# Linear attention with a routed expert layer: block tables computed on partitions, a shorter routing chain, four block classes, result loads from pair 54 and pads by pair 29

### What is the reference?

```python
x = x + attention(layernorm(x))        # 16 heads of 16, chunks of 128 tokens, elu(q) + 1, elu(k) + 1, running state
# experts: 16 of width 128, 4 groups of 4
scores = sigmoid(h @ gate_weight.T)    # h = layernorm(x)
choice = scores + e_bias
group_score = top2(choice in group).sum()
keep the 2 best groups, then the 4 best experts in them (ties: the lower index)
weight = scores[chosen] / scores[chosen].sum()
y = sum over the 4 chosen experts of weight * (silu(h @ gate.T) * (h @ up.T)) @ down.T
x = x + y
```

### Which lines change?

The DVE operations over blocks x experts are replaced by operations with the block number on the partition; a matmul by a matrix of ones on PE (stage tw) turns their per-partition results into the tables. A class of blocks is added (four for three). The routing operations compare with fewer instructions, the orders of all engines are changed, the pads are stored at pairs 14 to 29 (before at pairs 14 to 36), and the result loads are issued from pair 54 on, two for every three pairs.

```diff
-NCLASS = 3
+EARLIEST = 4
+NCLASS = 4
...
     "vector": {
...
-        "last": ["sl1", "su1", "at0", "ss0", "po3p", "cnt0", "gN0p", "sl2", "su2", "ss1", "at1", "fst0", "po0", "fst1", "sl3",
-                 "fst2", "r0p", "su3", "r1p", "fst3", "fst4", "po1", "r2p", "fst5", "ss2", "r3p", "at2", "r4p", "r5p", "r6p",
-                 "r7p", "r8p", "r9p", "ss3", "at3", "po2", "po3", "done0"],
+        "last": ["sl1", "ss0", "su1", "at0", "po3p", "cnt0", "gN0p", "fst0", "ss1", "fst1", "sl2", "fst2", "po0", "at1", "su2",
+                 "sl3", "r0p", "r1p", "r2p", "fst3", "r3p", "r4p", "r5p", "at2", "r6p", "ss2", "r7p", "r8p", "r9p", "po1",
+                 "su3", "at3", "po2", "ss3", "po3", "done0"],
...
-         15: ["tb1"], 16: ["tb2"], **{17 + n: [f"ge{n}"] for n in range(2 * GROUPS)}, 29: ["of0"], 30: ["of1"]}
+         15: ["tb1"], 16: ["tb2"], 17: ["of0"], 18: ["tw0"], 19: ["of1"]}
...
-            dve.tensor_tensor(cmp_[0][:, :, :, :], new, old, ALU.is_gt)
-            chain(dve.tensor_tensor(cmp_[1][:, :, :, :], new, old, ALU.is_equal))
-            chain(dve.tensor_tensor(cmp_[1][:, :, :, :], cmp_[1][:, :, :, :], lower, ALU.mult))
-            chain(dve.tensor_tensor(cmp_[0][:, :, :, :], cmp_[0][:, :, :, :], cmp_[1][:, :, :, :], ALU.add))
+            chain(dve.tensor_tensor(cmp_[:, :, :, :], new, old, ALU.subtract))
+            chain(dve.tensor_tensor(cmp_[:, :, :, :], cmp_[:, :, :, :], lower, ALU.is_gt))
...
+        def on_partitions(passed, step, expert, b):
+            n = passed.shape[1]
+            at_ = seg_scratch[:, 0:2 * n].rearrange("p (a e) -> p a e", a=2)
+            dve.scalar_tensor_tensor(at_[:, 0, :], passed, pcol, step, ALU.is_le, ALU.mult)
+            chain(dve.scalar_tensor_tensor(at_[:, 1, :], passed, pcol, expert, ALU.is_le, ALU.mult))
+            chain(dve.tensor_reduce(place[:, 0:2], at_, AX.X, ALU.add))
+            chain(dve.tensor_scalar(place[:, 0:1], place[:, 0:1], row_p, 1.0 / P, ALU.add, ALU.mult))
+            dve.tensor_scalar(diagonal[:, 0:b], ident[:, 0:b], place[:, 0:1], None, ALU.mult)
+            dve.tensor_scalar(diagonal[:, P:P + 2 * NB // PACK], digits[:, 0:2 * NB // PACK], place[:, 1:2], None, ALU.mult).then_inc(s_tw, 1)
+
+        def tables(bank, u, b, first):
+            dve.wait_ge(s_mr[bank], u + 1)
...
+            dve.tensor_scalar(row_table[:, b], d[:, 0:n], float(P), first, ALU.mult, ALU.add)
+            chain(dve.tensor_scalar(rowid[:, b], d[:, 0:n], float(P), first, ALU.mult, ALU.add))
+            dve.tensor_scalar(rowid[:, b], rowid[:, b], pcol, None, ALU.add)
...
-            elif n in (3, 4):
-                half = NA // 2
-                b = slice((n - 3) * half, (n - 2) * half)
-                chain(dve.tensor_tensor(ge, bnum[:, b].unsqueeze(2).to_broadcast([P, half, NE]),
-                                        inc_.unsqueeze(1).to_broadcast([P, half, NE]), ALU.is_ge))
-                chain(dve.tensor_reduce(of[:, b], ge, AX.X, ALU.add))
-                chain(dve.tensor_tensor(ge, ge, step.unsqueeze(1).to_broadcast([P, half, NE]), ALU.mult))
-                chain(dve.tensor_reduce(rowid[:, b], ge, AX.X, ALU.add))
+            elif n == 2:
+                on_partitions(incl[:, 0:2 * NE], steps[:, 0:2 * NE], digits[:, DELTA:DELTA + 2 * NE], NA)
             else:
-                rows_of(slice(0, NA), float(IDLE))
-                pack(slice(0, NA))
+                bank, u = turn(phase, t, "tw0")
+                tables(bank, u, slice(0, NA), float(IDLE))
...
+        def tw(phase, t, f, n, name):
+            bank = free(phase, t, name)
+            end = phase == "end"
+            pe.wait_ge(s_tw, 2 if end else 1)
+            pe.wait_ge(s_rz, 2)
+            w = diagonal.shape[1]
+            pe.matmul(b_m[bank][:, 0:w], ones[:, :], diagonal[:, :], start=True, stop=True).then_inc(s_mr[bank], 1)
...
-PADS = [14 + n * 3 // 2 for n in range(NE)]
...
-FIRST_RESULTS, FIRST_SUM = 63, 64
+PADS = list(range(14, 14 + NE))
+COMPLETE = {2 * tiles_: (tiles_ * TT * TOPK // P + NE) // 2 for tiles_ in (EARLIEST, EARLY, EARLY + 1, NT)}
+LOADS = {54 + u * 3 // 2: u for u in range(2 * EARLY)}
...
     def results(eng, u):
+        if u == 0:
+            scattered(eng, COMPLETE[2 * EARLIEST])
+        elif u in COMPLETE:
+            scattered(eng, COMPLETE[min(k for k in COMPLETE if k > u)])
```

More of the change, by code:

```diff
@@ L52 @@
 ROWS = IDLE + NE * REGION
-NNUM = 498
+NNUM = 355 + 2 * 144 // 6 + 64
 PACK = 6
@@ L169, in attention_turns @@
              for u in ([name + "a", name + "b"] if split_name(name)[0] in ("xT", "gT") else [name])]
-    assert len(names) % 2 == 0
+    assert len(names) % 2 == 0 or phase == "last"
     return {u: (n % 2, n // 2) for n, u in enumerate(names)}
@@ L267, in attention @@
      comb, wsum, x2T, lgT, selh, upper, ones, consts, slotbase, vsel, topv, eq, idx, excl_, incl,
[L268 to L274, removed]
+     tm, firsts, steps, place, diagonal, counted, full, ends, nseg, seg_scratch, nw, st2, mvs, rstd2, nmr) = g["router"]
+    dest0, slot0, idle_id, idle_to, nowhere, row0, padoff, pcol, before, row_p, digits = (
+        consts[:, a:b] for a, b in ((0, 16), (16, 32), (32, 48), (48, 64), (64, 80), (80, 96), (96, 97), (97, 98), (98, 354),
+                                    (354, 355), (355, NNUM)))
     def sb(name, shape, dt):
@@ L804, in router @@
             chain(dve.tensor_copy(slotbase[:, :], slot0))
+            r, d, step = digits[:, 0:DELTA], seg_scratch[:, 0:DELTA], digits[:, DELTA:]
+            chain(dve.tensor_scalar(d, r, 1.0, float(NE), ALU.is_equal, ALU.mult))
+            chain(dve.scalar_tensor_tensor(d, r, 0.0, d, ALU.is_equal, ALU.add))
+            chain(dve.tensor_scalar(r, r, 2.0, float(NE ** 2), ALU.is_equal, ALU.mult))
+            chain(dve.tensor_tensor(r, r, d, ALU.add))
+            chain(dve.tensor_scalar(step, step, float(NE), -float(NE), ALU.is_ge, ALU.mult))
+            chain(dve.tensor_scalar(step, step, 1.0, None, ALU.add))
+            chain(dve.tensor_copy(diagonal[:, :], ident[:, 0:1].to_broadcast([P, P + 2 * NB // PACK])))
+            dve.wait_ge(s_load, 64)
+            dve.tensor_scalar(tri[:, :], tri[:, :], -(2.0 ** -126), None, ALU.mult)
+            chain(dve.tensor_scalar(index[:, :], index[:, :], 1.0 / (2 * NE), None, ALU.mult))
         def gN(phase, t, f, n, name):
             dve.wait_ge(s_rs2, 2 * f + 2)
-            chain(dve.tensor_tensor(nw[:, 2, :], nw[:, 1, :], nw[:, 1, :], ALU.mult))
+            chain(dve.scalar_tensor_tensor(nw[:, 2, :], nw[:, 1, :], -0.5, nw[:, 1, :], ALU.mult, ALU.mult))
             chain(dve.scalar_tensor_tensor(nw[:, 2, :], mvs[:, :, 1], LN_EPS, nw[:, 2, :], ALU.add, ALU.mult))
-            chain(dve.tensor_scalar(nw[:, 2, :], nw[:, 2, :], -0.5, 1.5, ALU.mult, ALU.add))
             if f:
                 dve.wait_ge(s_x2n, f * JT)
-            chain(dve.tensor_tensor(rstd2[:, :], nw[:, 1, :], nw[:, 2, :], ALU.mult))
+            chain(dve.scalar_tensor_tensor(rstd2[:, :], nw[:, 2, :], 1.5, nw[:, 1, :], ALU.add, ALU.mult))
             dve.scalar_tensor_tensor(nmr[:, :], mvs[:, :, 0], -1.0, rstd2[:, :], ALU.mult, ALU.mult).then_inc(s_r2, 1)
@@ L865, in candidates @@
             largest(top8, tmp)
[L866 to L869, removed]
+            chain(dve.tensor_tensor(tokens(above), tokens(tmp), fourth, ALU.subtract))
+            chain(dve.scalar_tensor_tensor(tokens(key), tokens(above), 0.0, index[:, :].unsqueeze(1).to_broadcast([P, JT, NE]),
+                                           ALU.is_ge, ALU.mult))
+            chain(dve.scalar_tensor_tensor(key[:, :], above[:, :], 0.0, key[:, :], ALU.is_gt, ALU.add))
         def select(phase, t, f, name):
@@ L920, in count @@
         def count(phase, t, f, n, name):
-            chain(dve.tensor_tensor(counted[:, 1 if phase == "end" else 0, :], slotbase[:, :], slot0, ALU.subtract))
-        def pack(b):
-            w = slice(b.start // PACK, b.stop // PACK)
-            of_ = of[:, b].rearrange("p (w k) -> p w k", k=PACK)
-            chain(dve.tensor_copy(wordf[:, w], of_[:, :, PACK - 1]))
-            for k in reversed(range(PACK - 1)):
-                chain(dve.scalar_tensor_tensor(wordf[:, w], wordf[:, w], float(NE), of_[:, :, k], ALU.mult, ALU.add))
-            dve.tensor_copy(words[:, w], wordf[:, w]).then_inc(s_tab, 1)
@@ L933, in rows_of @@
-        def rows_of(b, base):
-            chain(dve.scalar_tensor_tensor(rowid[:, b], bnum[:, 0:b.stop - b.start], float(P), rowid[:, b], ALU.mult, ALU.add))
-            chain(dve.tensor_scalar(rowid[:, b], rowid[:, b], base, None, ALU.add))
-            chain(dve.tensor_scalar(row_table[:, b], rowid[:, b], 0.0, None, ALU.add))
-            chain(dve.tensor_scalar(rowid[:, b], rowid[:, b], pcol, None, ALU.add))
+            chain(dve.tensor_tensor(counted[:, 2 if phase == "end" else 1, :], slotbase[:, :], slot0, ALU.subtract))
@@ new lines, in tables @@
+        def tables(bank, u, b, first):
+            dve.wait_ge(s_mr[bank], u + 1)
```

(169 more changed lines are left out.)

31 lines of the change are left out of this document (16 added, 15 removed), and 52 rows, old and new, of the table ORDERS.

### What does the profiler show before the change?

One profiled execution on the slowest core, in us unless ns is written; L12 is line 12 of the kernel. 1 busy time (PEld: TensorE's weight loads), 2 busy tenths in 40 slices (PEclk: granted clock), 3 DMA queues, 4 the chain that ended last, 5 costly groups with the idle time before them and its releaser, 6 DMA issues.

```text
span 703.6 us, 15257 instructions
## 1 busy us (share of the span) xinstructions
PE 562.6 (80%) x4689; PEld 433.0 (62%) x4689; DVE 490.3 (70%) x1618; ACT 335.5 (48%) x704; POOL 283.6 (40%) x297
## 2 busy tenths in 40 slices
PE   0558898897988979879884499978989699998840
PEld 0336675665765657656662377856768588887630
DVE  2656989988899888898879735655664233334897
ACT  1436565374563745638441166534445355554420
POOL 3000000170440704407053276377777365655550
PEclk9969999898998999989887589999999999999985
DMA  5960705071160621707293355566666455569997
GB/s 152 294 90 2 90 20 73 10 175 35 66 152 10 158 51 57 161 1 174 44 336 149 95 148 160 136 180 183 202 192 192 134 171 172 160 202 406 407 397 251
DMA packets 63518, 107.10 MB, mean 152 GB/s; under 512 B 10320, under 2 KB 42448, under 8 KB 63440
## 3 DMA queue, kind: packets, MB, share of 16 engines
q1 hardware_dynamic: 42640, 62.23, 33.4%
q0 software_dynamic: 13056, 36.46, 15.5%
q10 hardware_dynamic: 7744, 7.44, 3.1%
HBM read 48.48 MB, written 45.02 MB: 133 GB/s over the span
## 4 chain that ended last, share of the span: by engine, by line
PE 43%; DVE 22%; issue 10%; ACT 10%; DMA 8%; POOL 5%; SPq 2%; ACTq 0%; DVEq 0%; POOLq 0%
PE gate_up L1551 11%; PE misc L1070 5%; PE y L1568 5%; PE misc L1163 3%; DMA front_parts<-rows_by_expert 3%; PE misc L1531 3%; DVE sc_lo L760 3%; PE num L1144 3%; POOL expert_results L1393 3%; DMA expert_results<-q_stack,target 3%; ACT token_rows L602 2%; PE misc L1181 2%; PE misc L1081 2%; ACT front_parts L544 2%; PE scores L1104 2%
## 5 line engine op out<-in xcount | busy, mean ns | idle before, releaser
L492 POOL DMA_INDIRECT rows_by_expert<-token_rows,row_index x128 | 128.4, 1003 | 298.2 <-DVE token_rows L906 261.6
L1393 POOL DMA_INDIRECT expert_results<-q_stack,target x144 | 144.1, 1001 | 87.5 <-ACT q_stack L1415 54.4
L1551 PE MATMUL gate_up<-we,bT 128*128 x576 | 152.7, 389 | 1.9 <-DVE act L1476 0.8
L1551 PEld LDWEIGHTS gate_up<-we,bT 128*128 128x128 f32 x576 | 105.1, 195 | 17.3 <-issue 6.2
L760 DVE SCALAR_TENSOR_TENSOR sc_lo<-scores,sc_hi 128x512 f16<-128x512 f32 x128 | 81.8, 682 | 14.9 <-ACT sc_hi L581 14.6
L581 ACT ACTIVATE sc_hi<-scores 128x512 f16<-128x512 f32 x128 | 69.1, 595 | 38.1 <-PE scores L1111 37.8
L1568 PE MATMUL y<-we,actT 128*128 x288 | 75.7, 385 | 11.5 <-DVE actT L1483 6.2
L1415 ACT ACTIVATE q_stack<-y,weight_target 128x256 f32<-128x256 f32 x144 | 60.4, 470 | 44.2 <-DMA expert_results<-q_stack,target 24.7
L1476 DVE TENSOR_TENSOR act<-silu,gate_up 128x256 f32<-128x256 f32 x72 | 30.3, 421 | 71.4 <-ACT silu L1407 71.4
L1401 ACT ACTIVATE bT<-misc 128x512 f32<-128x512 f32 x72 | 42.9, 597 | 74.6 <-PE misc L1531 70.7
L1568 PEld LDWEIGHTS y<-we,actT 128*128 128x128 f32 x288 | 53.5, 191 | 24.4 <-issue 17.3
(11 more groups left out here) (230 smaller groups left out, 1112.1 us busy)
## 6 DMA issues: line engine op xcount, KB each, us to landing
front_parts<-rows_by_expert SPq DMA_DIRECT2D x144, 134.0 KB
results<-expert_results SPq DMA_DIRECT2D x16, 1024.0 KB, 10.3
we<-wexp SPq DMA_DIRECT2D x16, 384.0 KB, 9.6
x_all<-x SPq DMA_DIRECT2D x8, 512.0 KB, 9.3
q_stack<-qT_hi SPq DMA_DIRECT2D x32, 128.0 KB
k_stack<-kT_hi SPq DMA_DIRECT2D x32, 128.0 KB
out<-x_all ACTq DMA_DIRECT2D x16, 256.0 KB, 7.0
expert_results<-q_stack,target POOLq DMA_INDIRECT x144
```

Source lines behind the costliest of these rows:

```text
L492: pool.indirect_dma_start(out=xg[:, :], out_offset=bass.IndirectOffsetOnAxis(ap=idx[:, f % 2, j * TOPK + k:j * TOPK + k + 1], axis=0), in_ ...
L1393: pool.indirect_dma_start(out=y4[:, :], out_offset=bass.IndirectOffsetOnAxis(ap=ids[n % NEXT][:, h, :], axis=0), in_=yb[n % NYB][:, h, :], ...
L1551: i = pe.matmul(out, xT[n % NXT][:, k, h * P:(h + 1) * P], w, start=(k == 0), stop=(k == KD - 1))
```

### What were the times without the change?

| What | Value |
|---|---|
| median of 3 runs | 707.73 us |
| the profiled execution: time, span | 705.44 us, 703.6 us |
| mean granted clock of PE | 0.911 |
| busy: PE, DVE, ACT, POOL | 562.6, 490.3, 335.5, 283.6 us |
| attention, tiles one by one | six windows of 45 us from 70 to 340 us: PE busy 39.1 to 40.1 us, DVE 38.8 to 40.1 us |
| last attention stage and the first pair's targets | DVE busy with hardly a gap from 370 to 400 us |
| PE in 380 to 420 us | 22.61 us busy of 40, granted clock 0.66 |
| POOL in 460 to 540 us | 61.41 us busy of 80 |
| undisturbed pair | gate_up of successive pairs starts at 558.21, 561.46, 564.70 us: 3.25 us apart |
| first result load, last sum | 626.0 us, 700.3 us (started) |
| one piece summed on DVE | four operations of 0.68 to 0.69 us |
| DMA rate in 640 to 670 us | 405 to 408 GB/s, the 16 engines busy all the time |

### What happened to the run time?

Run time went down by 5.2%.

The kernel after takes 670.48 us (median of 4 runs, 667.91 to 672.74) against 707.19 us for the kernel before in the same comparison. The ratio is 0.9477 with a 95% interval of 0.9434 to 0.9521: 5.2% faster.

A forecast was written before the change was run, and what follows sets the result against it. It took DVE to bound the end of attention, the last pad to hold pair 39, and DMA to limit the tail. Gains of 6, 8, 2, 16 and 4 us, together 36 less 2, gave 674 us, 659 to 692 in 8 of 10 cases.

The forecast's parts named there:

- The last attention stage: End of the attention part, bound by DVE: small operations replace the 624-element ones and routing shortens, 6 us saved.
- The pads by pair 29: Pair 39 waits for the last pad, so storing the pads by pair 29 gives back 8 us.
- The second table leaving DVE: Twelve steps of the second table leave DVE but are mostly hidden behind POOL's scatters: 2 us.
- The attention part: Shorter routing and norms drop about 1.2 us of DVE per tile; PE and new orders keep perhaps half: 4 us.
- The tail: From pair 54 DMA limits; spreading result loads takes 16 us off about 25 us of PE stalls and DVE's backlog.
- The way to 712 us: Strongest adverse case: added result loads starve block loads, pairs stretch from 3.25 to over 5 us, orders cost 1 us a tile.
- The 2 us for new collisions: Allowance of 2 us subtracted from the 36 us of gains, for new collisions; no place in the kernel named.

### Why was the prediction right in sum, and wrong in two terms?

The prediction was 674 us (659 to 692), and the kernel took 670.5 us. Of its five gains three were within 1.5 us, one was far too large (16 us for the tail, 3.5 measured) and one far too small (4 us for the attention part, 12.6 measured). That these two errors nearly cancel is luck. The largest part of what was measured, 12.6 of the 32.7 us between the two spans, is the attention part before its last stage: with the old orders of the engines' stages put back there, 11.0 of them went. The rest is 7.1 us from the block table that left DVE in the last attention stage, 7.0 us from the pads, 3.5 us between pairs 14 and 31 and 3.5 us in the tail, less 1.1 us in the other stretches.

**The last attention stage, 6 us forecast.** DVE was said to set its pace, and the table on partitions to be what shortens it. It came from 41.8 to 34.7 us, 7.1 us. In the kernel before PE stood idle for 16.7 us on end there (377.9 to 394.6 us) while DVE was busy for 14.8 of the 16 us from 378 to 394. With eight operations of 0.81 us put back on DVE the stage took 41.7 us again. The mechanism is shown, and the size was near. The Trainium skill's page "VectorE: DVE Perf Modes" (The TRN2 errata) gives (N + 151) / 0.96 ns for an fp32 tensor_tensor add. As an estimate for the comparisons and products over 624 elements that is 807 ns; the trace has 0.81 us. As an estimate for 16 elements it is 174 ns, nearly all of it the fixed part; the trace has mostly 0.17 to 0.18 us. So many small operations have a price of their own: DVE's busy time in the stage fell by 6.1 us (32.8 to 26.7), less than the 6.4 us of the eight large operations alone.

**The pads by pair 29, 8 us forecast.** The load of pair 39 waited for the last pad, which ACT stored at pair 36; the step from pair 36 to 37 took 10.3 us instead of 3.25. It is 3.2 us now. The line of PE that waited, in the kernel before:

```profile
554.28 1.11 PE L1531 MATMUL misc<-ident,front_parts 128*128 128x128 f32 x4 [5.53 <-DMA front_parts<-rows_by_expert]
```

Of the 7.0 us, 5.5 are this idle time; the other 1.5 are that PE, at a granted clock of 0.51 from 554 to 557 us, took 1.11 us for these four transposes (0.44 in an undisturbed pair) and 1.71 us for the gate_up behind them (0.86). The forecast of 8 us had the size slightly off: it put the next gate_up (the first product of a pair, done in two halves) 1.5 us behind the one at 545.9 us. That next one, the first half of pair 37's, came in time at 547.5 us. The one at 555.4 us is the second half, due a whole 3.25 us after 545.9. With the pads late again in the new kernel the 10.4 us step was back and the time was 678.3 us; with the pads early alone in the old kernel the step was 3.2 us and the time 695.7 instead of 706.8 us. The gap is shown from both sides, at 7.0 to 7.2 us.

**The second table leaving DVE, 2 us forecast.** Twelve steps of this table left DVE, and 2 us were expected from them. Pairs 14 to 31 came down by 3.5 us. But neither part does it alone: with the tables moved and the pads late they took 67.7 us, with the pads early and the old tables 67.6 us, with both 64.6 us, before 68.1 us. With both and the long routing chains they took 66.1 us. Why it takes both was not tried.

**The attention part, 4 us forecast.** The step said that 1.2 us less DVE work a tile is kept by half, and counted the new orders only as what might keep it. This step fails. From tile 0's to tile 6's statistics the kernel gained 12.6 us. With the old orders in the new kernel 11.0 us of them went, and the time was 683.6 us; what the shorter chains gave by themselves was the remaining 1.6 us, hardly more than the 1.4 us by which this stretch varies between kernels with the same attention code. With the new orders and the long chains 5.0 us went, and the time was 678.0 us. So the orders gave 7.7 us with the long chains and 11.0 us with the short ones, and the chains 1.6 us in the old order and 5.0 us in the new, though DVE was relieved of the same work in both: in the old order that work only came back as DVE's idle time. That could not be sized from busy shares; both engines stood at 86 to 89% before, and the question was in which waits the rest lay.

What the new orders do inside a tile is only partly seen. Slices of 3.2 us of one tile, first in the kernel before (columns: length, busy of PE, PEld, DVE, ACT, POOL, granted clock, DMA share, GB/s):

```profile
207.90:211.08 3.18, 2.25 (x35) 1.76 (x31) 3.08 (x11) 1.38 (x3) 0.00 (x0) 1.00 0.00 0
211.08:214.26 3.18, 1.83 (x10) 0.94 (x12) 2.87 (x15) 0.69 (x1) 0.00 (x0) 0.76 0.00 0
214.26:217.45 3.19, 2.31 (x20) 0.84 (x16) 3.02 (x14) 2.29 (x5) 0.00 (x0) 0.71 0.00 0
217.45:220.63 3.18, 2.29 (x62) 2.28 (x63) 2.97 (x10) 0.24 (x1) 0.00 (x0) 0.83 0.02 5
220.63:223.81 3.18, 3.18 (x23) 2.55 (x21) 2.85 (x13) 0.40 (x1) 0.00 (x0) 0.63 0.00 0
```

and slices of 3.0 us of the same tile in the kernel after:

```profile
206.20:209.20 3.00, 2.23 (x24) 1.15 (x24) 2.86 (x11) 1.41 (x3) 0.00 (x0) 1.00 0.00 0
209.20:212.20 3.00, 1.07 (x13) 0.99 (x12) 2.79 (x15) 1.82 (x4) 0.00 (x0) 1.00 0.00 0
212.20:215.20 3.00, 3.00 (x64) 2.82 (x62) 2.80 (x11) 0.00 (x0) 0.00 (x0) 0.50 0.02 5
215.20:218.20 3.00, 2.03 (x14) 1.60 (x14) 2.86 (x13) 0.83 (x2) 0.00 (x0) 0.93 0.00 0
```

PE waits for DVE here (2.2 and 1.8 us before; 1.9, 1.6 and 1.0 us after) and is sparse for some slices, and then its clock falls to the lower level of 1.2 GHz for a time: four slices with a mean clock under 1 before, two after, and over four tiles a mean of 0.90 against 0.96. As an estimate from these means, 0.90 is 20% of the time at the lower level, 36 of 178 us, and 0.96 is 13 of 168 us. Over the four tiles PE's busy time fell by 10.6 us (156.2 to 145.6) and its idle time not at all (22.1 and 22.5 us), so the whole gain can be told as time at the lower clock; it can also be told as DVE's idle time, which went from 20.9 to 14.7 us. Which of the two leads stays open: no run held one fixed. The Trainium skill's page "TensorE: Matmul & The Clock Gate" (Part 1) says that the gate goes by how busy PE has been; the slices agree in so far as each fall here comes behind slices in which PE was idle in part, with 1.07 us of PE work in the slice ahead of the one at 0.50. But not every such slice is followed by a fall: in the kernel before one with 1.60 us of work (195.2 to 198.4 us) was not.

**The tail, 16 us forecast.** The step took the bytes left from pair 54 on, about 30 MB at 408 GB/s, as what limits. It put the stalls of PE behind result loads at 9.9 us once and about as much once before, and with DVE's backlog of sums at 25 us, of which the early loads were to win back 16. This step fails by its premise and by its size. The 9.9 us were the time for which one block load was under way (656.46 to 666.40 us, in the chain of waits), and PE was busy for 8.1 of the 10 us from 656 to 666.

In the kernel before, over the last 15 steps between pairs, PE waited for block loads five times, 4.6 us in all and 1.9 us at most, and these steps took 56.1 us, only 7.3 us more than 15 undisturbed ones. In the kernel after the same steps took 56.7 us. PE waited for no block load any more, but five times, 4.5 us in all, for a copy on DVE (actT) that stood behind the sums of the results, more of which are now done between the pairs. So the early loads took the waits for block loads away, and the sums put others in their place.

The end behind the last pair went from 28.5 to 24.4 us, since most of DVE's backlog of sums was gone. With the loads from pair 63 on again the kernel took 671.2 instead of 670.5 us, which cannot be told apart, and 2.3 us more from pair 56 on in its trace. The DMA engines were busy for 0.96 of the time or more from 580 to 640 us; in the last 30 us they moved 141 to 203 GB/s. The last two loads need the last scatter: silu of the last pair at 646.5, its scatter issued at 654.7 (two more waits of PE behind the sums, 3.2 us, lie in between), loads at 657.2, landed at 662.9, sums to 668.3, output stored by 670.9 us. A bandwidth bound was applied to a stretch whose end is a chain of latencies. The way to 712 us that was thought likeliest, block loads starved and every pair stretched to over 5 us, did not come: the 15 steps were 3.8 us on average and 4.8 us at most.

**The 2 us for new collisions.** In the stretches where none of the five acts nothing was lost beyond 0.8 us. That 0.8 us is ahead of tile 0's statistics, which came at 98.4 to 100.8 us in four kernels with the same instructions up to there, so it cannot be put down to the change.

### What carries over to other kernels?

Cut both traces at the same events before anything is explained: it shows in which stretches the time went, and that terms which look settled by their sum may be wrong in both directions. Here work removed from a busy engine paid out 1.6 us in one order of the stages and 5.0 us in another, so shorten and reorder together and measure the four combinations. A load that is under way for 10 us in a chain of waits is not an engine that waits for 10 us: read the idle time of the engine itself before pricing what the load costs. And when transfers are moved earlier, price also the work that they release, and what it will stand in front of. A byte count over a peak rate bounds a stretch from below, but it does not tell the gain of moving transfers earlier when the last ones depend on the last result.

### What did the runs show of the hardware?

The same change in DVE's work, 3.6 to 3.7 us over four tiles, was worth nothing in one order of the stages (178.3 and 178.5 us) and 2.9 us in another (171.0 and 168.1 us), with PE's mean granted clock at 0.90 in both cases of the first and at 0.93 and 0.96 in the second. In the tail, 14 pairs took 52.0 us with 351 GB/s of DMA traffic beside them and 52.2 us with 375 GB/s, held up by sums on DVE in the first case and in good part by block loads in the second. Two block loads of 134 KB, issued behind 1 MB result loads, were under way for 10.9 and 9.9 us in the kernel before, where one ahead of all result loads took 2.0 us; PE's longest wait for one there was 1.9 us. With PE idle for 5.5 us, its granted clock was 0.51 in the 3 us behind. The Trainium skill's page "DMA: Bandwidth & Descriptors" (Specifications) has a fabric ceiling of 435 GB/s. The fullest windows of 10 us here stayed under it, with 408 GB/s before and 403 GB/s after.
